# A scaled and shifted copy out of PSUM, moved from ScalarE to VectorE

### What does this kernel compute?

```python
x = rotate(x, theta, phi)                       # pairs of features turned by an angle per sequence
# layer 1, one of 8 experts per sequence
h = gelu(einsum('bsh,bhi->bsi', x, Wi[e1]) + bi[e1])     # 128 -> 512
r = einsum('bsi,bih->bsh', h, Wo[e1]) + bo[e1] + x       # 512 -> 128
x = (r - mean(r)) * rsqrt(var(r) + 1e-12) * gamma[e1] + beta[e1]
# layer 2, one of 16 domains per sequence, 128 -> 32 -> 32 -> 128
hid = gelu(x @ down_W.T + down_b)
hid = expert_W[e2] @ hid + expert_b[e2] + domain_emb[e2]
x = layernorm(hid @ up_W.T + up_b + x) * ln_gamma + ln_beta
# layer 3: Gram-Schmidt of U and V (32 columns each) gives a basis
response = x @ basis @ basis.T[:, :R] @ resp_w.T + resp_b + safety_bias
return x + strength(mean(x), safety_score) * response
```

### What was edited?

Each of the 38 copies is done by VectorE with one `tensor_scalar` (multiply, add) in place of ScalarE's `activation`. On VectorE it stands right behind the statistics of the step, and the last one behind the window loop. TensorE's last three `turn`s, which stood in three different steps of the second stage, stand together ahead of the first `expert`.

```diff
-            act.wait_ge(s["ew_done"], 2)
-            act_load, act_at = window_regs(act, "act", cw_i, SO * (NSLOT - Q))
-            def to_order(w):
-                act_load(w)
-                at_w = act_at(w)
-                act.wait_ge(s["y1T_done"], w + 1)
-                act.activation(x1T[:, :, bass.ds(at_w, Q * SO)], T1[:, 0:NP].rearrange("p (k g) -> p g k", g=G),
-                               ACT.Identity, scale=vecW[:, IC, w:w + 1], bias=vecW[:, IC + 1, w:w + 1])\
-                   .then_inc(s["x1T_done"], 1)
             for w in range(W + 1):
-                if 0 <= w - 4 < W:
-                    to_order(w - 4)
...
             for t in range(-1, NQ + 4):          # ScalarE
-                if t == 1:
-                    to_order(W - 1)
...
-                if t < 1:
-                    to_order(W - 2 + t)
...
+            dve.wait_ge(s["vec_done"], 1)
+            dve.wait_ge(s["ew_done"], 2)
+            dve_load, dve_at = window_regs(dve, "dve", cw_i, SO * (NSLOT - Q))
+            def to_order(w):
+                dve_load(w)
+                at_w = dve_at(w)
+                dve.wait_ge(s["y1T_done"], w + 1)
+                dve.tensor_scalar(x1T[:, :, bass.ds(at_w, Q * SO)], T1[:, 0:NP].rearrange("p (k g) -> p g k", g=G),
+                                  vecW[:, IC, w:w + 1], vecW[:, IC + 1, w:w + 1], ALU.mult, ALU.add)\
+                   .then_inc(s["x1T_done"], 1)
             for w in range(W + 3):
                 j, v, u = w, w - 2, w - 3
                 gs = j < A
                 if 0 <= v < W:
                     dve.wait_ge(s["mm2_done"], v + 1)
                     dve.bn_stats(bst[:, :], OT[v % 3][:, 0:NP]).then_inc(s["bst_done"], 1)
+                if 0 <= w - 4 < W:
+                    to_order(w - 4)
                 if gs:
...
             dve.wait_ge(s["saf_done"], 1)
+            to_order(W - 1)
...
             for t in range(-1, NQ + 4):          # TensorE
-                if t == 1:
-                    turn(W - 1)
                 if 0 <= t < NQ:
                     expert(t)
                 if 0 <= t + 1 < NQ:
                     down(t + 1)
-                if t < 1:
-                    turn(W - 2 + t)
+                if t == -1:
+                    turn(W - 3)
+                    turn(W - 2)
+                    turn(W - 1)
```

### What does the profiler show before the change?

One profiled execution on the slowest core, in us unless ns is written; L12 is line 12 of the kernel. 1 busy time (PEld: TensorE's weight loads), 2 busy tenths in 40 slices (PEclk: granted clock), 3 DMA queues, 4 the chain that ended last, 5 costly groups with the idle time before them and its releaser, 6 DMA issues.

```text
span 171.1 us, 4299 instructions
## 1 busy us (share of the span) xinstructions
PE 153.4 (90%) x1249; PEld 139.6 (82%) x1249; DVE 123.8 (72%) x569; ACT 107.0 (63%) x316; POOL 84.4 (49%) x128
## 2 busy tenths in 40 slices
PE   6589779899999999999999999999999999964860
PEld 3046678899999999999999999986788999963860
DVE  1989977676879989998999886925336678794541
ACT  3197405626577777777777777473789988864320
POOL 8600020242735555555555543212049999999972
PEclk9978957999999999999999999999999999999555
DMA  3980792242566468534444334000000010111112
GB/s 97 336 353 15 241 384 114 65 119 61 156 204 232 151 153 191 157 122 132 123 123 126 123 123 128 12 6 0 0 0 4 0 41 26 63 61 65 61 76 108
DMA packets 12456, 19.47 MB, mean 114 GB/s; under 512 B 5721, under 2 KB 5906, under 8 KB 12306
## 3 DMA queue, kind: packets, MB, share of 16 engines
q1 hardware_dynamic: 11324, 16.13, 30.0%
q0 software_dynamic: 784, 2.62, 4.1%
q10 hardware_dynamic: 326, 0.45, 1.0%
HBM read 16.55 MB, written 2.65 MB: 112 GB/s over the span
## 4 chain that ended last, share of the span: by engine, by line
PE 71%; DVE 13%; POOL 7%; issue 3%; ACT 2%; DMA 1%; POOLq 1%; SPq 0%; ACTq 0%; DVEq 0%
PE bank L812 21%; PE bank L796 20%; DVE xr L556 6%; PE bank L768 4%; PE bank L922 4%; PE bank L908 4%; PE bank L821 3%; PE bank L807 3%; POOL out L309 2%; POOL x2k L304 2%; DVE ang L490 2%; PE bank L932 2%; PE bank L956 2%; POOL x2k L302 1%; ACT eobd L425 1%
## 5 line engine op out<-in xcount | busy, mean ns | idle before, releaser
L398 ACT ACTIVATE hT<-bank,vecW 128x128 f32<-128x128 f32 x152 | 43.1, 366 | 5.5 <-PE bank L796 5.5
L812 PE MATMUL bank<-wo,hT 128*128 x304 | 42.2, 282 | 0.0
L796 PE MATMUL bank<-xT,wi 128*128 128x128 f32 x304 | 40.4, 276 | 0.8 <-ACT xT L361 0.8
L263 POOL TENSOR_TENSOR gsv<-Zp,phalf 64x1 f32<-64x1 f32 x32 | 17.4, 545 | 43.7 <-DVE Zp L597 43.6
L796 PEld LDWEIGHTS bank<-xT,wi 128*128 128x128 f32 x304 | 37.1, 192 | 1.2 <-ACT xT L361 1.0
L812 PEld LDWEIGHTS bank<-wo,hT 128*128 128x128 f32 x304 | 36.9, 192 | 0.4
L383 ACT ACTIVATE x1T<-bank,vecW 128x128 f32 x38 | 17.4, 457 | 23.1 <-PE bank L821 23.1
L269 POOL TENSOR_TENSOR rstd<-ve,mhalf 128x1 f32<-128x1 f32 x38 | 20.7, 544 | 13.0 <-DVE ve L605 13.0
L593 DVE BATCH_NORM_STATS2 bst<-bank 128x6 f32<-128x128 f32 x38 | 11.3, 298 | 9.5 <-PE bank L812 7.6
L612 DVE TENSOR_SCALAR y<-bank,mv,rstd 128x128 f32<-128x128 f32 x38 | 15.5, 409 | 0.3 <-POOL rstd L269 0.3
L768 PEld LDWEIGHTS bank<-place,xr 128*128 128x128 f32 x64 | 11.0, 238 | 4.1 <-DVE xT L550 2.4
(11 more groups left out here) (193 smaller groups left out, 296.8 us busy)
## 6 DMA issues: line engine op xcount, KB each, us to landing
wi<-in_l_w SPq DMA_DIRECT2D x38, 256.0 KB, 2.8
xb<-in_x SPq DMA_DIRECT2D x4, 512.0 KB, 6.7
wo<-in_l_w SPq DMA_DIRECT2D x1, 2048.0 KB, 10.4
prm<-in_params SPq DMA_DIRECT2D x1, 852.5 KB, 9.3
dw_by_batch<-dG SPq DMA_DIRECT2D x1, 512.0 KB, 4.2
dW<-dw_by_batch SPq DMA_DIRECT2D x4, 128.0 KB, 3.1
cst<-in_const_f ACTq DMA_DIRECT2D x1, 297.0 KB, 3.3
lnr<-in_ln_rows ACTq DMA_DIRECT2D x1, 128.0 KB
```

Source lines behind the costliest of these rows:

```text
L263: pool.tensor_tensor(gsv[:, 0:1], Zp[:, w:w + 1], phalf[0:2 * A, :], ALU.pow)\
L398: act.activation(hT[:, w % 2, c * NP:(c + 1) * NP], half(w, c), ACT.Gelu, bias=vecW[:, c, w:w + 1]).then_inc(s["gelu_done"], 1)
L796: last = mm(half(w, c), wi[:, w % NWI, c * D:(c + 1) * D], xT[:, w * Q:(w + 1) * Q, :].rearrange("p q s -> p (q s)"), start=True, stop=True)
L812: last = mm(OT[w % 3][:, 0:NP], hT[:, w % 2, c * NP:(c + 1) * NP], wo[:, bass.ds(e, 1), c * D:(c + 1) * D].rearrange("p o d -> p (o d)"), ...
```

### What were the times without the change?

| | before |
|---|---|
| time, median of 3 runs (range) | 172.68 us (172.31 to 172.77) |
| time of the profiled execution | 172.9 us |
| its span | 171.1 us |
| TensorE busy, matmuls | 153.4 us (90%) |
| VectorE busy | 123.8 us (72%) |
| ScalarE busy | 107.0 us (63%) |
| GpSimd busy | 84.4 us (49%) |
| the copy into `x1T`, ScalarE | 38 times, 457 ns each |
| `y1`, VectorE, 128x128 out of PSUM | 38 times, 409 ns each |
| share of the chain that ended last: TensorE, VectorE | 71%, 13% |

### What was predicted before the run?

TensorE sets the window stage's pace with VectorE nearly full; the copy makes VectorE the limit. Windows 8.3 - 0.7 absorbed + 0.5 later steps + 2.0 second stage's start = 10.1 us; 172.7 + 10.1 = 182.8 us, between 179.0 and 186.5.

### Did it help?

Change in run time: +5.2%.

| | before | after |
|---|---|---|
| time, median | 172.69 us (171.93 to 173.14, 10 runs) | 183.41 us (180.42 to 184.84, 10 runs) |
| ratio to before | | 1.0519, 95% interval 1.0481 to 1.0557 |
| profiled execution, its time and span | 172.9 us, 171.1 us | 181.79 us, 180.0 us |
| VectorE busy | 123.8 us | 133.0 us |
| ScalarE busy | 107.0 us | 92.0 us |

The ratio compares fast runs alone and leaves out the six slower of the ten runs after, 183.39 to 184.84 us. By it the time after is 1.0519 x 172.69 = 181.65 us, and that is the time explained here; the median of all ten lies 10.7 us above before.

What follows compares the result with a forecast made beforehand.

Steps and rivals of the forecast that it cites:

- The sum: Whole kernel: 8.3 - 0.7 + 0.5 + 2.0 = 10.1 us added to 172.7, giving 182.8 us.
- The main cause, as foreseen: Window stage: with the copy VectorE becomes the limit instead of TensorE, over 26 windows, 8.3 us.
- The size of that term: Windows 6 to 32: VectorE needs 2.43 us each, 0.32 more than TensorE; 26 x 0.32 = 8.3 us.
- 0.7 that slack absorbs: Window stage: about 0.7 us absorbed, since TensorE needs y1 only that much later than it is ready.
- VectorE's spare time: One window of 2.11 us: VectorE's own sequence ends at 71.48, leaving it 0.06 us to spare.
- The register loads: Windows: loading the copy's offset on VectorE could add some 0.1 us a window, outside the sum.
- The steps behind Gram-Schmidt: Steps after Gram-Schmidt: about 0.5 us comes back as cost, where splitting the biases fills VectorE.
- The turns ahead of the first expert: Second stage's start: three turns, each waiting for the copy before, put expert at about 121.0 us; net +2.0 us.
- The 0.3: Second stage: 0.3 us taken back for a turn that leaves a later step.
- The other side: Windows stay 2.11 us, ScalarE's shorter work starts gelu and second stage sooner: near 172.0 us; faster 0.02, within 0.3% 0.02.

### Why was the prediction right and where it missed?

The forecast was 182.8 us (179.0 to 186.5), slower with a chance of 0.96. By the ratio to before the time is 181.65 us: direction and range held. The sum held partly because its errors cancelled: the windows were put too high and the fall of the clock was not foreseen.

**The main cause, as foreseen.** The kernel works through 38 windows of 128 rows, and in most of them VectorE also does one step of Gram-Schmidt. Before the change VectorE's sequence filled 1.97 of the 2.11 us that TensorE took for a window, and with the copy it became the limit. Over the 26 windows that have both the copy and such a step, from step 6 to step 32, TensorE took 59.72 us instead of 54.97: 4.75 of the 8.90 us by which the profiled spans differ. The wait is for VectorE's sequence and not for the copy's buffer. With one unrelated instruction of VectorE left out that takes 0.18 us a window (the reciprocal of Gram-Schmidt), the same windows took 55.99 us, while a second buffer for the turned window left them at 59.72. ScalarE's lighter load gave nothing back: it became 15.0 us less busy, and its waits for TensorE's matmuls grew from 28.6 to 43.2 us.

**Through which engine that sequence runs.** The prediction took VectorE's own instructions to fill the window, with a chain with Gram-Schmidt among them. The traces show that this chain, which has a square root on GpSimd in its middle, is the longer of the two by a hair. The instruction behind `y1` (the normalized rows) needs that square root; in the windows it starts 0.38 us behind `y1`, as the root ends only 0.03 us ahead of it (69.95 + 0.54 against 70.52 before the change, 74.25 + 0.54 against 74.82 after). Where an instruction of the same kind has its root long done, it starts 0.33 us behind `y1` in both kernels. So some 0.05 us a window is a wait for GpSimd, and the copy adds its full 0.32 us to that chain because it stands in VectorE's queue ahead of the shuffle that starts the chain. A copy placed behind that shuffle was not tried.

**The size of that term was wrong.** The step was "2.05 + 0.38 = 2.43 us a window, 0.32 more than TensorE", VectorE's sequence and a copy priced like `y1`: 8.3 us for 26 windows, and 7.6 after 0.7 that slack absorbs. Measured were 2.27 us in three windows of four and 2.46 in the fourth. At that pace 26 windows are 60.3 us, 5.3 more than before; 4.75 arrived, so some 0.5 was absorbed, near the 0.7 allowed. Two things were misread. VectorE's spare time was taken from the end of its last instruction to the next start, 0.06 us; but the trace after has the statistics start 0.20 us behind the start of the Z update (the last instruction of the Gram-Schmidt step), while that one is still running for 0.08 us more, against 0.34 us before the change, so the spare was 0.14. And the copy was sized by `y1` with the wait for GpSimd in it, 0.38 us, where the copy's follower came 0.32 us behind it. 2.11 - 0.14 + 0.32 = 2.29 comes close to the measured 2.27.

For such a copy the Trainium skill, page "VectorE: DVE Perf Modes", section "The TRN2 errata — SBUF-src ops pay a fixed extra latency per instruction", has 120 cycles and one per element at 0.96 GHz from PSUM to SBUF, which makes an estimate of 248 / 0.96 = 258 ns for 128 elements. The trace shows 398 ns for the copy and 320 ns from its issue to the next, so the measurement decides, and the estimate would be too low here.

**The register loads.** "Some 0.1 us a window" was allowed beside the sum. Every fourth copy starts 0.17 us later and makes its window 0.19 us longer, 0.05 us a window. It did not hide.

**The steps behind Gram-Schmidt.** 0.5 us was put on steps 32 to 37, where VectorE has no such step but splits the biases; they took 12.57 us for 12.41, so 0.16.

**The turns ahead of the first expert.** A turn is TensorE's transpose of a normalized window; three of them now stand ahead of the second stage's first matmuls (the first expert). The start was put 2.2 us later, at 121.0 us from 118.76, and 0.3 was taken back for a turn that leaves a later step: +2.0. The first expert starts 2.39 us later relative to step 37, and the mechanism is the one forecast: each turn waits for `y1`, and `y1` for the copy of the turn before. The 0.3 cannot be read off by itself.

**The clock, which the prediction missed.** The sum took only the pause itself. Behind it the first experts ran at half clock: the granted clock was 1.00 up to the pause and 0.50 from 126 to 128 us, and the first expert took 1.86 us where the third took 1.03. The way from the first to the fourth expert took 12.14 us instead of 10.00, 2.14 us that stand in no term. With TensorE's three turns back in their old places and the copy still on VectorE, the granted clock stayed at 1.00, that way took 10.46 us, and the kernel took 178.09 us against 181.65. The kernel before with only those turns and their copies put together took 176.83 us against 172.7. The only trace of it, of an execution of 181.5 us, has the clock at 0.56 in the eleven microseconds behind, so the order alone can bring the fall, with the copy on ScalarE too. The Trainium skill, page "TensorE: Matmul & The Clock Gate", section "What's actually happening", says that "the default state is throttled, and activity releases the throttle"; the traces agree as far as they go, with 1.00 up to the pause and 0.50 behind it.

**The other side.** That the kernel gets faster or stays the same, because the copy fits into gaps of VectorE's waits, was given 0.02 each. A part of it did fit (0.14 us of spare a window instead of 0.06), but the copy needs 0.32.

With the turns back and the reciprocal out together the kernel took 174.01 us against 172.62. Leaving out the reciprocal does not undo the copy, but gives VectorE back 0.18 of its 0.32 us elsewhere. So the two costs, the lengthened window and the order of the turns, account for all but some 1.4 us, and 1.1 of these lie in the windows again.

### What carries over to other kernels?

Two engines can be at their limit in the same stage: before moving work to one, take its period apart from issue to issue, and find which followers start before their predecessor ends and which wait for another engine; a price read off a row whose follower waits is too high. In an in-order queue an instruction whose consumer is not urgent still holds up everything behind it; here three small handshakes in a row ahead of urgent matmuls cost their own length and then the clock. When the work behind a new pause is dense matmuls, price it at both clocks before trusting the sum.

### What did the runs show of the hardware?

- The clock fell behind short pauses. In the kernel after, TensorE waited 1.22 and 0.93 us, with turns between, and ran the next experts at 0.50. In the kernel before with turns and copies together the waits were 0.75 and 0.72 us; there the clock still held for some 2 us, over the first expert, and was 0.50 from 125 us on (in a trace of one of that kernel's longest executions). With the turns back in their places, TensorE had a 0.40 us wait there and the clock stayed at 1.00. What in the activity decides this was not taken apart.
- The time of the kernel after goes largely with its clock. Of its ten executions the three longest (184.56 to 184.84 us) had a mean granted clock of 0.905, those of 183.39 and 183.43 us 0.912 to 0.913, those of 181.66 to 181.95 us 0.920 to 0.923, and the one of 180.42 us 0.930. One of 183.65 us does not fit, with 0.933. Where in these executions the clock was low is not shown, but in the traces there are the way from the first to the fourth expert took 12.14 us in the kernel after, and 13.46 and 13.49 in two variants with the same order of turns. The ten runs after spread over 4.4 us, the four with the turns back over 0.5 us (177.86 to 178.34). The kernel before spread over 1.2 us in ten runs but over 4.2 us (170.87 to 175.09) in seven others, so the place behind the turns is not the only source of spread.
- A register load ahead of an instruction with an offset from a register shows as 0.17 us on a full VectorE, and as nothing on ScalarE, where the copy waited some 0.55 us for TensorE anyway.
